# Scores with zero-padded queries over 128 rows, and the transposes of x1 and of the next x behind the last turned keys

## The diff under test

The turned queries are stored twice as wide: for each side (upper or lower head of a pair) a tile of 128 rows in which the other head's 64 rows stay zero, blanked once by GpSimd. The score matmul then takes all 128 rows of the query tile and of the key tile. A query tile is copied out of PSUM by two ScalarE copies of 64 rows in place of one of 128 rows.

The transposes of x1 and of the next xc (`turn_three`) move from the end of slot 0 to behind the turned keys of slot 1 and the projection that follows; ScalarE's copies of them move behind the exponentials of the second quad. The transpose of the context is gone: the program is given it transposed, and a second DMA of 64 KB per batch loads it. The cross dots move to behind the scores of the third quad and the values, and VectorE's masking and maximum of them behind the third quad's maximum.

Outside the turns: the cross x2T copy stands ahead of the drain of slot 2; the mixing of the first four sets begins one tile earlier; and for the last four sets the power on GpSimd is replaced by a square root on ScalarE and a reciprocal on VectorE, and the last normalisation of the last three sets goes from GpSimd to VectorE, with mix and centre of each set next to each other.

```diff
+            pool.memset(qT[HD:128, :, 0, :, :], 0.0)
+            pool.memset(qT[0:HD, :, 1, :, :], 0.0).then_inc(s_blank, 1)
...
             def rotT_copy(b, r, c):
                 act.wait_ge(s_rotT, 4 * b + c + 1)
-                act.activation(rotT[:, r, c % 2, 4 * (c // 2):4 * (c // 2) + 4, :],
-                               turn_ps.rearrange("p (a b) -> p a b", a=4), ACT.Copy).then_inc(s_rotT_sb, 1)
+                turned = turn_ps.rearrange("p (a b) -> p a b", a=4)
+                four = slice(4 * (c // 2), 4 * (c // 2) + 4)
+                if c % 2:
+                    act.activation(kT[:, r, four, :], turned, ACT.Copy).then_inc(s_rotT_sb, 1)
+                else:
+                    act.activation(qT[0:HD, r, 0, four, :], turned[0:HD], ACT.Copy)
+                    act.activation(qT[HD:128, r, 1, four, :], turned[HD:128], ACT.Copy).then_inc(s_rotT_sb, 1)
...
-                    rows_ = slice(HD * side, HD * side + HD)
-                    ins = pe.matmul(score_ps[t % 2][:, j * N:(j + 1) * N], rotT[rows_, r, 0, pair, :],
-                                    rotT[rows_, r, 1, pair, :], start=True, stop=True)
+                    ins = pe.matmul(score_ps[t % 2][:, j * N:(j + 1) * N], qT[:, r, side, pair, :], kT[:, r, pair, :],
+                                    start=True, stop=True)
...
@@ turn_three
-                after(pe, s_rotT_sb, made(4 * b + 3, 4 * B))
+                after(pe, s_rotT_sb, made(4 * b + 4, 4 * B))
...
-                    pe.transpose(turn_ps[:, 0:N], x1[:, t.ring(-2), :], ident[:, :])
-                    ins = pe.transpose(turn_ps[:, N:2 * N], ctx_in[:, t.ring(-2), :], ident[:, :])
+                    ins = pe.transpose(turn_ps[:, 0:N], x1[:, t.ring(-2), :], ident[:, :])
...
@@ iteration of TensorE
                     project(b + 1, t.ring(1), 1)
-                if t.has(-2) or t.has(2):
-                    turn_three(t)
                 drain(b, 0)
...
                     transpose_rot(b, 3)
-                if t.has(-2):
-                    pe.wait_ge(s_x1ctxT_sb, b - 1)
-                    after(pe, s_y2, b - 2)
-                    pe.matmul(small_ps, x1ctxT[:, 0, :], x1ctxT[:, 1, :], start=True, stop=True).then_inc(s_dots, 1)
                 if t.has(1):
                     project(b + 1, t.ring(1), 2)
+                if t.has(-2) or t.has(2):
+                    turn_three(t)
...
+                if t.has(-2):
+                    pe.wait_ge(s_x1T_sb, b - 1)
+                    after(pe, s_y2, b - 2)
+                    pe.wait_ge(s_ctx[t.ring(-2)], 32 * (b // 2))
+                    pe.matmul(small_ps, x1T[:, :], ctxT_in[:, t.ring(-2), :], start=True, stop=True).then_inc(s_dots, 1)
                 if t.has(0):
                     transpose_probs(b, 0)
...
@@ end of ScalarE's and VectorE's streams
+            act.activation(table[:, :], euler[:, :], ACT.Sqrt)
+            gate_first(FIRST_SETS - 1)
+            norm_f.deviation(act, FIRST_SETS, WIDE, (FIRST_SETS - 1) % Z_RING * WIDE)
+            norm_3.deviation(act, FIRST_SETS, WIDE, (FIRST_SETS - 1) % Z_RING * WIDE)
...
             for k in range(FIRST_SETS, len(SETS)):
+                invert(norm_f, k)
                 add_residual(k)
+            for k in range(FIRST_SETS, len(SETS)):
+                invert(norm_3, k)
+                last_norm(k)
```

More of the change, by code:

```diff
@@ L98, in decoder_kernel @@
 def decoder_kernel(nc, x, ctx_kv, ln_gamma, ln_beta, w_qkv, w_out, b_out, gate_w, gate_b,
-                   w1, b1, w2, b2, ffn_g, ffn_b, rope, masks, route, out):
+                   w1, b1, w2, b2, ffn_g, ffn_b, rope, masks, route, ctx_t, out):
     with ExitStack() as stack:
@@ L153, in decoder_kernel @@
         hold = sb("hold", [128, 1])
+        table = sb("table", [128, 1])
         zeros = sb("zeros", [128, max(FULL) * W])
@@ L163, in decoder_kernel @@
         ctx_in = sb("ctx_in", [128, 2, D])
+        ctxT_in = sb("ctxT_in", [128, 2, N])
         xc = sb("xc", [128, 2, D])
@@ L170, in decoder_kernel @@
         rot = sb("rot", [128, 2, CHUNK])
-        rotT = sb("rotT", [128, 2, 2, PAIRS, N])
+        qT = sb("qT", [128, 2, 2, PAIRS, N])
+        kT = sb("kT", [128, 2, PAIRS, N])
         v_sb = sb("v_sb", [128, 2, H * HD])
@@ L180, in decoder_kernel @@
         x1 = sb("x1", [128, 2, D])
-        x1ctxT = sb("x1ctxT", [128, 2, N])
+        x1T = sb("x1T", [128, N])
         cdots = sb("cdots", [128, N])
@@ L237, in __init__ @@
                 self.s_rstd = sem(name + "_rstd_made")
+                self.s_dev = sem(name + "_deviation_made")
                 self.tiles_done = 0
@@ L258, in root, with deviation, invert @@
                                    ALU.pow).then_inc(self.s_rstd, 1)
+            def deviation(self, act, n, k, at):
+                act.wait_ge(self.s_veps, n)
+                act.activation(self.veps[:, at:at + k], self.veps[:, at:at + k], ACT.Sqrt).then_inc(self.s_dev, 1)
+            def invert(self, dve, n, k, at):
+                dve.wait_ge(self.s_dev, n)
+                dve.reciprocal(self.rstd[:, at:at + k], self.veps[:, at:at + k]).then_inc(self.s_rstd, 1)
         norm_x, norm_1, norm_2 = Norm("norm_x"), Norm("norm_1"), Norm("norm_2")
@@ L288, in decoder_kernel @@
         s_half = sem("half_set")
+        s_blank = sem("other_heads_blanked")
         s_zeros = sem("zeros_set")
@@ L310, in decoder_kernel @@
         s_probsT_sb = sem("probsT_copied")
-        s_x1ctxT_sb = sem("x1ctxT_copied")
+        s_x1T_sb = sem("x1T_copied")
         s_cexp = sem("cross_exp_made")
@@ L352, in decoder_kernel @@
         s_y3 = sem("ffn_residual_added")
-        s_res = sem("final_normalised_by_VectorE")
-        s_res_pool = sem("final_normalised_by_GpSimd")
+        s_res = sem("final_normalised")
         s_out = sem("out_stored")
@@ L393, in clear_group, with load_ctx @@
                     clear(g, e * STRIDE[g], FULL[g])
+            def load_ctx(n):
+                after(sp, s_cross, n - 1)
+                sp.dma_start(ctx_in[:, n % 2, :], ctx_kv[n]).then_inc(s_ctx[n % 2], 16)
+                sp.dma_start(ctxT_in[:, n % 2, :], ctx_t[n]).then_inc(s_ctx[n % 2], 16)
             def iteration(t):
@@ L410, in iteration @@
                                  w2.rearrange("e (f p) d -> p (e f) d", p=128)).then_inc(s_w2, 16)
[L411 to L415, removed]
+                if t.has(-1) and b < B:
+                    load_ctx(b - 1)
             turns(iteration)
@@ L442, in store @@
                 n0, n1 = SETS[k]
[L443 to L446, removed]
+                sp.wait_ge(s_res, k + 1)
                 sp.dma_start(out[n0:n1].rearrange("b p d -> p b d"), res[:, n0:n1, :]).then_inc(s_out, 16)
@@ L453, in _ @@
                 load(u)
+            load_ctx(B - 1)
             for u in range(LEAD, ALL_TILES):
@@ L559, in iteration @@
                     exps(b, 0)
-                if t.has(-2) or t.has(2):
-                    act.wait_ge(s_turned, b + 3)
-                if t.has(-2):
[L563 to L570, removed]
                 drain(b, 0)
@@ L579, in iteration @@
                     exps(b, 1)
+                if t.has(-2) or t.has(2):
+                    act.wait_ge(s_turned, b + 3)
+                if t.has(-2):
+                    act.activation(x1T[:, :], turn_ps[:, 0:N], ACT.Copy).then_inc(s_x1T_sb, 1)
+                if t.has(2):
+                    after(act, s_proj, 6 * (b + 1))
+                    for xn in (xn_f, xn_hi):
+                        act.activation(xn[:, t.ring(2), :], turn_ps[:, 2 * N:3 * N], ACT.Identity, bias=beta,
+                                       scale=gamma).then_inc(s_xn, 1)
                 drain(b, 1)
@@ L596, in iteration @@
                     act.activation(x2T[:, t.ring(-3), :], turn_ps[:, 0:N], ACT.Copy).then_inc(s_x2T_sb, 1)
+                drain(b, 2)
                 if t.has(0):
@@ L631, in _ @@
                         gate_first(k)
-            for k in range(len(MIX_AT), len(SETS)):
+            act.activation(table[:, :], euler[:, :], ACT.Sqrt)
[3 more added lines that the diff above has]
+            for k in range(FIRST_SETS, len(SETS)):
                 gate_first(k)
+            for norm in (norm_f, norm_3):
+                for k in range(FIRST_SETS, len(SETS)):
+                    norm.deviation(act, k + 1, WIDE, k % Z_RING * WIDE)
         @block.gpsimd
         def _(pool):
+            pool.memset(qT[HD:128, :, 0, :, :], 0.0)
+            pool.memset(qT[0:HD, :, 1, :, :], 0.0).then_inc(s_blank, 1)
+            pool.wait_ge(s_blank, 1)
             pool.wait_ge(s_half, 1)
@@ L681, in shift @@
                                    ffnb_bc[:, :].unsqueeze(1).to_broadcast([128, n1 - n0, D]), ALU.add).then_inc(s_shifted, 1)
[L683 to L691, removed]
             def send(u):
@@ L726, in iteration @@
                         wqkv_low(c)
+                if t.has(0):
+                    normalise(b, 1)
                 if t.has(2):
@@ L730, in iteration @@
```

(32 more changed lines are left out.)

7 lines of the change are left out of this document (removed).

## The computation

```python
x = layernorm(x + attention(layernorm(x)*g + b))     # 16 heads of 64, rotary, w_qkv 128 x 3072
x = layernorm(x + softmax((x @ ctx^T - mask)/sqrt(128)) @ ctx)   # one cross head of width 128
x = layernorm(x + moe(x))    # 8 experts, top 2, 128 -> 512 -> 128, own layernorm on the mix
# inside attention:
scores = einsum('bhid,bhjd->bhij', qr, kr) * scale   # qr, kr: 64 wide per head
probs = softmax(scores); out = einsum('bhij,bhjd->bhid', probs, v) @ w_out + b_out
```

## The kernel as it stood

| what | value |
|---|---|
| median time of 3 runs | 451.4 us (451.18 to 451.74) |
| profiled execution, its own time | 453.11 us |
| its span | 451.3 us |
| PE / DVE / ACT / POOL busy over the span | 390.5 / 301.4 / 298.2 / 300.3 us |
| granted clock of PE in 44 to 300 us | 1.00 of full speed |
| granted clock in 300 to 320 us, 320 to 436 us | 0.74, 0.93 |
| one turn, from one batch's first scores to the next's (207.67 to 225.22 us) | 17.55 us |
| scores of one quad, 8 passes | 1.16 us, 64 times |
| copy of one turned tile (rotT, 128x512) by ACT | 0.594 us mean, 64 times |
| last instruction of DVE ends | 440.40 us |
| the last normalisation of one set: POOL / DVE | 1.57 to 1.70 us / 0.60 us |

### Its profile

The page is one execution under the profiler, slowest core; times in us unless marked ns, Lnnn a source line. Parts: engine busy times, 40 slices in busy tenths (PEclk is TensorE's granted clock), DMA queues, the critical chain, the costliest instruction groups (busy, mean ns, idle before and its releaser), DMA issues.

```text
span 451.3 us, 10694 instructions
## 1 busy us (share of the span) xinstructions
PE 390.5 (87%) x3073; PEld 342.3 (76%) x3073; DVE 301.4 (67%) x1012; ACT 298.2 (66%) x1060; POOL 300.3 (67%) x386
## 2 busy tenths in 40 slices
PE   3899999999999999999999999957778997999100
PEld 1678888888888888888878887746778997999100
DVE  5676787897887888976889788651242342368780
ACT  5487767777767778687776876854675675788110
POOL 3886675676677666769897787570445577667543
PEclk9999999999999999999999999995998999999755
DMA  7999200000000000000000000016344765796301
GB/s 246 322 407 354 60 1 8 7 1 8 7 2 6 3 7 7 4 12 26 15 26 6 20 21 12 20 53 182 107 141 123 200 191 159 220 285 191 98 31 35
DMA packets 31708, 40.88 MB, mean 91 GB/s; under 512 B 4130, under 2 KB 20548, under 8 KB 31652
## 3 DMA queue, kind: packets, MB, share of 16 engines
q1 hardware_dynamic: 28960, 34.87, 25.6%
q0 software_dynamic: 2496, 5.25, 3.3%
q10 hardware_dynamic: 196, 0.08, 0.1%
HBM read 24.84 MB, written 15.34 MB: 89 GB/s over the span
## 4 chain that ended last, share of the span: by engine, by line
PE 68%; DVE 8%; ACT 6%; POOL 6%; issue 5%; DMA 3%; SPq 1%; ACTq 1%; POOLq 0%; DVEq 0%
PE ps L1232 13%; PE ps L1240 7%; PE ps L1296 7%; PE ps L1252 6%; PE ps L1308 6%; PE ps L1396 6%; PE ps L1206 5%; PE ps L1183 4%; PE ps L1185 4%; PE ps L1184 4%; ACT probs L531 3%; PE ps L1356 1%; PE ps L1286 1%; POOL x_slots L657 1%; DVE sums L860 1%
## 5 line engine op out<-in xcount | busy, mean ns | idle before, releaser
L531 ACT ACTIVATE probs<-ps,negmax 128x128 f32<-128x128 f32 x256 | 90.8, 380 | 5.9 <-DVE negmax L804 5.8
L1232 PE MATMUL ps<-rotT 64*128 64x128 f32 x512 | 73.9, 285 | 0.6 <-ACT rotT L548 0.5
L497 ACT ACTIVATE g_sb<-ps,vec_cols 128x128 f32<-128x128 f32 x184 | 57.5, 365 | 23.8 <-PE ps L1296 23.4
L1232 PEld LDWEIGHTS ps<-rotT 64*128 64x128 f32 x512 | 61.7, 187 | 13.6 <-issue 6.8
L697 POOL DMA_INDIRECT y_tokens<-y_out,y_to x46 | 45.3, 985 | 40.0 <-DVE y_out L952 36.3
L538 ACT ACTIVATE probsT<-ps 128x512 f32<-128x512 f32 x64 | 38.3, 599 | 48.5 <-PE ps L1240 48.5
L672 POOL TENSOR_TENSOR probs<-probs,rden 128x512 f32<-128x512 f32 x64 | 66.7, 1042 | 1.7 <-DVE rden L809 1.4
L667 POOL TENSOR_TENSOR rot<-rope_cos,rope_sin 128x256 f32<-128x256 f32 x64 | 46.5, 726 | 19.8 <-DVE rope_sin L799 19.3
L1296 PE MATMUL ps<-xT,w_in 128*128 128x128 f32 x368 | 58.6, 284 | 0.7 <-ACT g_sb L497 0.7
L1308 PE MATMUL ps<-w_sb,g_sb 128*128 x368 | 57.0, 279 | 2.5 <-DVE y_out L952 2.5
L531 ACT ACTIVATION_READ_ACCUMULATOR probs<-ps,negmax 128x1 f32 x256 | 56.3, 220 | 0.0
(11 more groups left out here) (131 smaller groups left out, 835.3 us busy)
## 6 DMA issues: line engine op xcount, KB each, us to landing
w_in<-in_L_ffn_w_dram SPq DMA_DIRECT2D x46, 256.0 KB, 2.9
x_slots<-zeros SPq DMA_DIRECT2D x8, 680.0 KB, 8.8
x_slots<-zeros SPq DMA_DIRECT2D x8, 408.0 KB, 8.2
x_in<-x_slots SPq DMA_DIRECT2D x46, 68.0 KB
y_pair<-y_tokens SPq DMA_DIRECT2D x8, 256.0 KB, 3.8
w_sb<-in_L_attn_w_qkv_dram SPq DMA_DIRECT2D x6, 256.0 KB, 4.6
ctx_in<-in_ctx_dram SPq DMA_DIRECT2D x16, 64.0 KB, 1.8
out_dram<-y_pair SPq DMA_DIRECT2D x8, 128.0 KB
```

The costliest lines, as they stand in the source:

```text
L497: ins = act.activation(g_sb[:, u % 2, f, :], h_ps[which][:, j * SLOTS:(j + 1) * SLOTS], ACT.Gelu, bias=vec_cols[:, bass.ds(e * FT + (2 + f ...
L531: e = act.activation(probs[:, t, h, :], score_ps[t % 2][:, h * N:(h + 1) * N], ACT.Exp, bias=negmax[:, t, h:h + 1], accum_out=den[:, t, h: ...
L1232: ins = pe.matmul(score_ps[t % 2][:, j * N:(j + 1) * N], rotT[rows_, r, 0, pair, :], rotT[rows_, r, 1, pair, :], start=True, stop=True)
```

## Expected

TensorE was taken to bound the turns, until ScalarE or VectorE stands in the way. 12 us from the turns and 2 us from the tail led from 451.3 us to a likeliest 437 us, between 431.5 and 443.5.

## Measured

New time over old: 0.9685, so faster.

The changed kernel takes 437.24 us (median of 4 executions, 436.23 to 438.04), the kernel before 451.3 us beside it: a ratio of 0.9685, 95% interval 0.9663 to 0.9708, so 14.1 us less. The profiled execution is the fastest of the four (436.23 us, span 434.4 us), and that of before was slow for its kind (453.11 us, span 451.3 us). So the two traces differ by 16.9 us, 2.8 us more than the medians.

A forecast was written before the change was run, and what follows sets the result against it.

The forecast's parts named there:

- TensorE bounds the turns, and the 64-row form is dear at its edges: Turns: TensorE, busy all 60 us, sets the time; a 64-row quad followed by full-width work should save 0.29 us.
- A net gain of 0.7 to 1.0 us a turn, 12 us in all: Turns: savings less 0.22 us of new idle time for the dots; 11 to 16 us over 16 turns, 12 taken.
- I expect some small new waits: Turns: ScalarE gets 0.59 us more per query copy, 1.2 us a turn; small new waits, so 12 us taken.
- The tail ends 2 us earlier: Tail: GpSimd ends 4.2 us after VectorE's last instruction; with VectorE faster, the last store may start 2 us earlier.
- The expert tiles keep their pace: Expert tiles: they run at the same pace as before, with no gain or loss of their own.
- Start earlier by what the turns gain: Start of the expert tiles: it comes earlier by just what the turns gain, taken as 12 us.
- The way to the other side: Turns: second query copy and moved copies make ScalarE late, TensorE waits 1.1 us or more each, 454 us; slower 0.04.

## Afterwards

### Why the prediction was right, and what in it was wrong

The prediction gave 437 us, and 437.24 were measured. But its sum was 12 us from the turns and 2 from the tail, and the measured parts are others: 7.6 us from the turns, 6.2 from the tail, 10.4 from the hand-over and the first expert tiles, less 4.4 us at the start and 2.8 in the later tiles. (These are parts of two single traces, which differ by 16.9 us where the medians differ by 14.1.) That the total came out at the forecast is luck: errors of several us cancelled.

- **TensorE bounds the turns, and the 64-row form is dear at its edges.** Right, and the main cause within the turns. With the score matmuls alone put back to 64 rows, all else as changed, the kernel took 450.0 us (0.9896 of the kernel before, against 0.9685 with 128 rows), and a turn 17.94 us instead of 17.10. A quad followed by full-width work held TensorE 0.89 us instead of 1.08, and what stood ahead of it 0.1 us less, as forecast. A quad followed by the 64-column values saved 0.1, at the low end of the forecast.
- **A net gain of 0.7 to 1.0 us a turn, 12 us in all.** This term was mis-sized: a steady turn gained 0.63 us, and all turns 7.6 us. Up to batch 9 it was 5.7 us. From batch 9 to 15, where tokens are being routed, only 1.9 us: TensorE waited 5.5 us for VectorE's copy of the logits there, against 0.9 us before. The forecast took the steady turn for all sixteen. It put ScalarE at about 88% and VectorE at 87% in the shorter turn; they were at 85% and 84%.
- **"I expect some small new waits" from ScalarE's second query copy.** In the changed order they are small, about 0.2 us a turn at the turned keys. They would not have been in the old one: with the padding alone the kernel took 454.2 us, ratio 1.0016. TensorE then waits in each turn for ScalarE to copy x out of the shared bank, a gap of 0.46 us. So the form and the moved transposes pay together: the new order and the second query copy, with the scores at 64 rows, make the turn 0.21 us longer, the padding alone makes it 0.26 us shorter, the whole change makes it 0.63 us shorter.
- **The tail ends 2 us earlier.** The mechanism was right and the term too small. With the tail alone changed the kernel took 445.4 us, ratio 0.9834; some 1.5 us of what its trace gained is a higher granted clock ahead of the first expert tile, and not the tail. The work itself ends about 2 us earlier, as forecast. But another 4.5 us had been spent behind it, nearly all at the meeting of all engines: 6.7 us from the last work to the end of the span, and 2.2 once GpSimd has no part in the tail. Whether it matters that GpSimd works until the end, or which of its instructions it runs, was not tried. The forecast looked at the last instruction and took the rest of the span as fixed.
- **"The expert tiles keep their pace."** Wrong. The first 13 tiles took 31.1 us instead of 39.1. The step that failed was to leave two small moves unread, the copy of x2T ahead of the drained tiles and the earlier copy of the logits. With both put back in the changed kernel the tiles took 38.8 us and the kernel 444.6 us (ratio 0.9790). In these turns a copy of 0.29 us had stood behind a table load of 1.28 us and 1.14 us of Gelus, and TensorE waited 2.42 us for it. The waits for x2T and the logits come to 4.0 us; another 3.5 us are passes at a lower granted clock, 0.96 over these tiles against 1.00 in the changed kernel. The two moves were not tried apart.
- **The later expert tiles didn't keep their pace either.** They took 70.3 us instead of 67.5. At tile 20 they gained 2.8 us, as VectorE's last step for the pair weights, which had kept it waiting 4.6 us for GpSimd, moved six tiles on. At tiles 32 to 35, where ScalarE waits 4.0 us for the load of the pairs, they lost 5.7 us. With the mixing a tile later the stretch still took 70.2 us and the wait was 2.5 us, so the cause of this loss is not shown.
- **"Start earlier by what the turns gain."** The way from the last batch's scores to the first expert tile also became 2.4 us shorter, which wasn't forecast. Some 1.5 us of it can be chance: a kernel with the same work there took 1.5 us less at a granted clock of 0.74 and 1.00 in two stretches of 5 us against 0.50 and 0.80. The rest goes with the new order of the turns, and which of the moves did it was not tried.
- **Nothing was forecast for the fill of the pipeline, and it cost 4.4 us.** The copies of the next x moved behind what ScalarE does in slot 1, and in the second turn that includes four weight conversions of 2.5 us together. With only these put behind the copies again the kernel took 434.0 us (ratio 0.9585) and the first scores started 2.7 us earlier. Of the other 1.8 us some 1.5 lie in the moved transpose of the next x, by the traces: it stands behind a projection now, and TensorE starts the transposes of the first turned queries at 15.67 us instead of 14.13, once ScalarE has copied that x out. The blanking by GpSimd isn't their cause, as the kernel with the padding alone started its scores at 19.03 us.
- **The way to the other side**, ScalarE late by 1.1 us or more in each turn and 454 us in all, did not come about with the whole change. A milder form of it did in the kernel with the padding alone, with a gap of 0.46 us a turn. It took 454.2 us, but beside 452.9 for the kernel before, so it was as fast as that and not 2.6 us slower.

The kernel became 14.1 us faster by the medians. This has three causes of like size: the full-row scores together with the transposes moved out of their way (7.6 us net over the turns; 0.84 us a turn at 128 rows against 64), the orders of the drain turns (7.7 us over the first 13 tiles when undone), and the tail taken off GpSimd (6.2 us, of which 4.5 behind the last work). The hand-over added 2.4 us, in part by chance, and the fill and the later tiles took 4.4 and 2.8 us back.

### What to carry to other kernels

Where TensorE is full, price a matmul group from its start to the start of the next group, with the one ahead of it: a half-height form can cost more at its edges than the empty rows of the full one. When a saving on one engine is paid with work on another, move what shares a buffer with that work in the same change, and look at the fill and drain turns one by one, because an order that is right in the steady turn can put a small copy behind a table load or a weight conversion there. Look also at what lies between the last useful instruction and the end of the span; it isn't always fixed.

### What was unexpected of the hardware

- The end of the program cost 4.6 us at the meeting of all engines when GpSimd did the last normalisations and powers, in the two kernels that kept this tail, and 0.2 us in the six runs in which VectorE and ScalarE did them.
- A change of ScalarE's table took 1.31 us from the end of one function to the start of the next (332.83 to 334.14 us in the kernel before), with no further gap.
- Two copies of 64 rows took as long each (0.58 and 0.59 us) as one of 128 rows (0.59 us): splitting a copy by rows doubled it.
- The granted clock ahead of the first expert tile differed between two kernels with the same work there: the same 16 passes of the values held TensorE for 1.90 us in one (310.23 to 312.13 us) and 1.02 us in the other (310.09 to 311.11 us). What decided it is open.
